# Attention stage of a three-stage layer: tiles written out without a loop, and another order on TensorE

**Trace summary.** How to read it: one execution, slowest core, us unless ns; L and a number is a source line. 1 busy time by engine, 2 the same in 40 slices (tenths; PEclk the granted TensorE clock), 3 DMA queues, 4 the chain that set the end, 5 groups by cost and what they waited for, 6 DMA issues and landing times. The chain is left out here.

```text
span 2103.5 us, 46275 instructions
## 1 busy us (share of the span) xinstructions
PE 1618.4 (77%) x14384; PEld 1295.0 (62%) x14385; DVE 1453.0 (69%) x4222; ACT 822.6 (39%) x1554; POOL 915.6 (44%) x1293
## 2 busy tenths in 40 slices
PE   2675999999972777767767767777258899999983
PEld 2564899999951454544544535545156799999972
DVE  6574555445486499979979979999957655455474
ACT  4553544444431333323333333333152344444431
POOL 1266322222074666656656656666201622222065
PEclk9987999999975999999999999999559999999997
DMA  9400223322252688777777777888524022212135
GB/s 205 166 1 24 73 90 99 100 90 95 78 170 68 160 216 208 191 184 198 198 184 192 204 179 191 210 207 210 118 68 198 26 61 65 65 60 65 46 96 150
DMA packets 214638, 273.89 MB, mean 130 GB/s; under 512 B 78672, under 2 KB 194128, under 8 KB 210128
## 3 DMA queue, kind: packets, MB, share of 16 engines
q1 hardware_dynamic: 200720, 234.65, 41.8%
q0 software_dynamic: 13760, 37.26, 6.5%
HBM read 149.70 MB, written 122.16 MB: 129 GB/s over the span
## 5 line engine op out<-in xcount | busy, mean ns | idle before, releaser
L458 PE MATMUL psum<-work,expert_weights 128*128 128x256 f16 x5280 | 634.7, 279 | 34.0 <-DVE work L872 27.7
L458 PEld LDWEIGHTS psum<-work,expert_weights 128*128 (+1 forms) x5280 | 526.0, 100 | 109.8 <-issue 18.5
L1195 PE MATMUL psum<-gate_weights,work 128*128 128x272 f16 (+1 forms) x3840 | 457.0, 273 | 139.1 <-ACT expert_weights L1330 58.0
L1195 PEld LDWEIGHTS psum<-gate_weights,work 128*128 128x128 f16 x3840 | 338.0, 100 | 218.7 <-ACT expert_weights L1330 121.2
L986 POOL DMA_INDIRECT work<-token_rows,tokens_of_slots x156 | 147.7, 947 | 467.3 <-PE psum L383 440.2
L870 DVE SCALAR_TENSOR_TENSOR work<-work,psum 128x512 f32<-128x512 f32 x220 | 151.1, 687 | 289.1 <-ACT work L651 288.8
L1330 ACT ACTIVATE expert_weights<-psum 128x544 f32<-128x544 f32 x256 | 159.8, 624 | 463.6 <-PE psum L1228 463.6
L473 PE MATMUL psum<-expert_weights,work 128*128 (+1 forms) x2640 | 326.6, 274 | 6.5 <-DVE work L878 6.5
L473 PEld LDWEIGHTS psum<-expert_weights,work 128*128 128x128 f16 x2640 | 254.6, 98 | 36.2 <-issue 5.9
L878 DVE TENSOR_TENSOR work<-work 128x512 f16<-128x512 f32 x220 | 159.2, 724 | 165.7 <-ACT work L658 165.7
L658 ACT ACTIVATE work<-work 128x512 f16<-128x512 f32 x220 | 138.5, 630 | 337.8 <-DVE work L872 337.6
(11 more groups left out here) (153 smaller groups left out, 1445.4 us busy)
## 6 DMA issues: line engine op xcount, KB each, us to landing
gates<-expert_weights SPq DMA_DIRECT2D x128, 576.0 KB, 5.1
expert_weights<-gates SPq DMA_DIRECT2D x128, 576.0 KB, 7.4
slot_outputs<-gate_weights SPq DMA_DIRECT2D x78, 256.0 KB, 2.1
expert_weights<-in_w SPq DMA_DIRECT2D x18, 512.0 KB, 10.9
split_weights<-expert_weights SPq DMA_DIRECT2D x18, 512.0 KB, 2.8
expert_weights<-split_weights SPq DMA_DIRECT2D x1, 9216.0 KB, 37.5
token_rows<-gate_weights SPq DMA_DIRECT2D x2, 4096.0 KB, 14.8
expert_weights<-in_W_a SPq DMA_DIRECT2D x17, 256.0 KB, 4.3
```

The source lines that it names most:

```text
L458: last = pe.matmul(ps[:, h, c * ITEM:(c + 1) * ITEM], g.wf[:, bass.ds(wbase + off, P)], xt[par][:, lx, k], start=(i == 0), stop=(i == 5))
L1195: last = pe.matmul(out, left[:, l, k], right[r][:, k], start=(i == 0), stop=(i == 5))
```

**Starting point.**

- time, median of 3 runs: 2108.07 us (2106.67 to 2108.54)
- profiled execution, its own time: 2105.3 us
- its span in the trace: 2103.5 us
- granted TensorE clock, mean: 0.926
- TensorE busy (matmul): 1618.4 us, 77%
- VectorE busy: 1453.0 us, 69%
- ScalarE busy: 822.6 us, 39%
- GpSimd busy: 915.6 us, 44%

**Task.**

```python
def attention(x, norm_w, W_v, W_a, W_out):
    h = rmsnorm(x, norm_w)
    v = (h @ W_v.T).reshape(B, T, H, M)
    gate_logits = (h @ W_a.T).reshape(B, T, H, M, M + 1)
    gates = softmax(gate_logits, axis=-1)
    a0, A = gates[..., 0], gates[..., 1:]
    def step(state, t):                     # one after the other, T steps
        new = einsum('bhij,bhj->bhi', A[:, t], state) + a0[:, t] * v[:, t]
        return new, new
    _, ys = scan(step, zeros(B, H, M), arange(T))
    return x + ys.reshape(B, T, D) @ W_out.T
```

**Change tried.**

- The loop over tiles is gone: all 36 passes are written out, on every engine, so tile numbers are constants.
- Slots: pair j of tile `it` uses slot (8 it + j) mod 3, as before, but the last two pairs of a tile are no longer finished inside its own pass: their turned maxima, subtraction and exponentials run in the first two pairs of the next pass.
- TensorE's order in pair j: turned maxima of the pair two back; the waits for the slot; then the first head's logits, the subtraction of the pair two back, the second head's logits. Where the pair has a product beside it (j = 1, 2, 4, 7), that product runs first, then the subtraction, then both heads' logits. Before, the order was: product beside, both heads' logits, subtraction of the pair two back, turned maxima of the pair one back.
- The logits are signalled by head, not by pair, and VectorE waits for each head. ScalarE copies a pair's maxima right before that pair's exponentials; its copies of the turned output move behind the exponentials of the last pair of the tile before.

```diff
--- before.py
+++ after.py
@@ -1107,17 +1107,16 @@
 
         def iterations(eng, body):
 
-            for it in range(LAG_A):
-                body(it, it // 2, it % 2, turn_of(it))
-            with eng.Fori(0, (TILES - 2 * LAG_A) // 6) as q:
-                for u in range(LAG_A, LAG_A + 6):
-                    body(6 * q + u, 3 * q + u // 2, u % 2, turn_of(u))
-            for it in range(TILES - LAG_A, TILES + LAG_A):
-                body(it, it // 2, it % 2, turn_of(it))
-
-        def turn_of(it):
-
-            return PAIRS_OF_HEADS * it % 3
+            for it in range(TILES + LAG_A):
+                body(it, it // 2, it % 2)
+
+        def slot(it, j):
+
+            return (PAIRS_OF_HEADS * it + j) % 3
+
+        def last_user(j):
+
+            return (0, j - 3) if j >= 3 else (1, j - 3 + PAIRS_OF_HEADS)
 
         def on(it, lag):
 
@@ -1146,7 +1145,7 @@
                              g.g_dram[kpar][4 * j:4 * j + 4].rearrange("h (b t) c -> (h b) (t c)", b=BATCH)
                              ).then_inc(g_in[kpar], 16)
 
-            def body(it, q, par, rot):
+            def body(it, q, par):
                 kpar = 1 - par
                 kept_now = count(it - 2)
                 written = count(16 * (it - LAG_O) + 16)
@@ -1198,22 +1197,22 @@
 
             def slot_free(it, j):
 
-                if not (early(it, 1) and j < 3):
-                    pe.wait_ge(ex_ok, PAIRS_OF_HEADS * it + j - 2)
-                if j == 2 and on(it, LAG_A):
-                    pe.wait_ge(ot_full, it - LAG_A + 1)
-                if j == 4:
-                    pe.wait_ge(v_sb, it + 1)
-                if j == 5 and ahead(it):
-                    pe.wait_ge(ht_full, it + 2)
-                if j == 7 and on(it, LAG_A):
-                    pe.wait_ge(o_sb, it - LAG_A + 1)
-
-            def logits(par, j, r):
-                for s in range(2):
-                    h = 2 * j + s
-                    last = product(lp[r][:, s, 0:GATE], ht[par], [x[:, :, h * GATE:(h + 1) * GATE] for x in wa])
-                last.then_inc(l_ps, 1)
+                back, i = last_user(j)
+                if early(it, back):
+                    return
+                pe.wait_ge(ex_ok, PAIRS_OF_HEADS * (it - back) + i + 1)
+                if i == 1:
+                    pe.wait_ge(v_sb, it - back + 1)
+                if i == 2 and ahead(it - back):
+                    pe.wait_ge(ht_full, it - back + 2)
+                if i == 4 and on(it - back, LAG_A):
+                    pe.wait_ge(o_sb, it - back - LAG_A + 1)
+                if i == 7 and on(it - back, LAG_O):
+                    pe.wait_ge(ot_full, it - back - LAG_O + 1)
+
+            def logits(par, j, s, r):
+                h = 2 * j + s
+                product(lp[r][:, s, 0:GATE], ht[par], [x[:, :, h * GATE:(h + 1) * GATE] for x in wa]).then_inc(l_ps, 1)
 
             def turn_maxima(it, j, r):
                 pe.wait_ge(mx_ok, HEADS * it + 2 * j + 2)
@@ -1231,7 +1230,7 @@
 
             pe.wait_ge(ident_b_ok, 1)
             pe.wait_ge(spread_ok, 1)
-            h_transpose(0, 0, 2)
+            h_transpose(0, 0, slot(-1, 7))
 
             def values(par, r):
                 for c in range(KD):
@@ -1250,37 +1249,50 @@
                     last = product(beside[r][:, c], ot, [x[:, :, c * P:(c + 1) * P] for x in wo])
                 last.then_inc(o_ok, 1)
 
-            def body(it, q, par, rot):
+            def beside_product(it, j, par, r):
+
+                if j == 1 and on(it, 0):
+                    values(par, r)
+                elif j == 2 and on(it, 0) and ahead(it):
+                    h_transpose(it + 1, 1 - par, r)
+                elif j == 4 and on(it, LAG_A):
+                    out_product(it, r)
+                elif j == 7 and on(it, LAG_O):
+                    out_transpose(it, r)
+                else:
+                    return False
+                return True
+
+            def body(it, q, par):
                 for j in range(PAIRS_OF_HEADS):
+                    r = slot(it, j)
+                    i = (j - 2) % PAIRS_OF_HEADS
+                    of = it - 1 if j < 2 else it
+                    subtracting = 0 <= of < TILES
+                    if subtracting:
+                        turn_maxima(of, i, slot(of, i))
                     if on(it, 0):
                         slot_free(it, j)
                     elif j == 4:
                         pe.wait_ge(ex_ok, PAIRS_OF_HEADS * TILES)
+                        pe.wait_ge(ot_full, it - LAG_A + 1)
                     elif j == 7 and on(it, LAG_O):
                         pe.wait_ge(o_sb, it - LAG_A + 1)
                     if j == 0 and on(it, 0):
                         pe.wait_ge(ht_lo, it + 1)
-                    r = (rot + j) % 3
-                    if j == 1 and on(it, 0):
-                        values(par, r)
-                    if j == 2 and on(it, 0) and ahead(it):
-                        h_transpose(it + 1, 1 - par, r)
-                    if j == 4 and on(it, LAG_A):
-                        out_product(it, r)
-                    if j == 7 and on(it, LAG_O):
-                        out_transpose(it, r)
-                    if on(it, 0):
-                        logits(par, j, r)
-                    if j == 0 and on(it, 1):
-                        subtract(it - 1, PAIRS_OF_HEADS - 1, (rot + 2) % 3)
-                    if on(it, 0):
-                        if j >= 2:
-                            subtract(it, j - 2, (r + 1) % 3)
-                        if j >= 1:
-                            turn_maxima(it, j - 1, (r + 2) % 3)
-                if on(it, 0):
-                    subtract(it, PAIRS_OF_HEADS - 2, (rot + PAIRS_OF_HEADS - 2) % 3)
-                    turn_maxima(it, PAIRS_OF_HEADS - 1, (rot + PAIRS_OF_HEADS - 1) % 3)
+                    if beside_product(it, j, par, r):
+                        if subtracting:
+                            subtract(of, i, slot(of, i))
+                        if on(it, 0):
+                            logits(par, j, 0, r)
+                            logits(par, j, 1, r)
+                    else:
+                        if on(it, 0):
+                            logits(par, j, 0, r)
+                        if subtracting:
+                            subtract(of, i, slot(of, i))
+                        if on(it, 0):
+                            logits(par, j, 1, r)
 
             iterations(pe, body)
 
@@ -1297,7 +1309,7 @@
             def h_columns(k, par, r):
                 act.wait_ge(ht_ps, k + 1)
                 if not early(k, 2):
-                    act.wait_ge(l_ps, PAIRS_OF_HEADS * (k - 1))
+                    act.wait_ge(l_ps, HEADS * (k - 1))
                 act.activation(ht[par][:, 0], beside[r], ACT.Copy)
                 if not early(k, 1):
                     act.wait_ge(ht_lo, k)
@@ -1320,7 +1332,7 @@
             for k in range(2):
                 h_row(k, k)
                 x_self(k)
-            h_columns(0, 0, 2)
+            h_columns(0, 0, slot(-1, 7))
 
             def exponential(it, par, j, uses, r):
 
@@ -1355,30 +1367,27 @@
                     act.wait_ge(x_add, k)
                 act.activation(halves(out_rows), beside[r], ACT.Copy, scale=1.0 / WS).then_inc(o_sb, 1)
 
-            def body(it, q, par, rot):
-                if on(it, 1):
-                    exponential(it - 1, 1 - par, PAIRS_OF_HEADS - 1, q - (1 if par == 0 else 0), (rot + 2) % 3)
-                if on(it, LAG_A):
-                    out_columns(it - LAG_A, (rot + 2) % 3)
+            def body(it, q, par):
                 for j in range(PAIRS_OF_HEADS):
-                    r = (rot + j - 2) % 3
-                    if on(it, 0):
-                        if j >= 2:
-                            exponential(it, par, j - 2, q, r)
-                        if j >= 1:
-                            copy_maxima(it, j - 1, (r + 1) % 3)
-                        if j == 3:
-                            values(it, par, r)
-                        if j == 4 and ahead(it):
-                            h_columns(it + 1, 1 - par, r)
-                        if j == 5 and (not isinstance(it, int) or it + 2 < TILES):
-                            h_row(it + 2, par)
-                            x_self(it + 2)
+                    i = (j - 2) % PAIRS_OF_HEADS
+                    r = slot(it - 1 if j < 2 else it, i)
+                    if j < 2 and on(it, 1):
+                        copy_maxima(it - 1, i, r)
+                        exponential(it - 1, 1 - par, i, q - (1 if par == 0 else 0), r)
+                    if j == 1 and on(it, LAG_A):
+                        out_columns(it - LAG_A, r)
+                    if j >= 2 and on(it, 0):
+                        copy_maxima(it, i, r)
+                        exponential(it, par, i, q, r)
+                    if j == 3 and on(it, 0):
+                        values(it, par, r)
+                    if j == 4 and on(it, 0) and ahead(it):
```

(16 more changed lines are left out.)

**Estimate beforehand.** The prediction took VectorE to bound the attention. From 2108 us it took 27 us for the jumps and a net 5 us for the new order, giving 2076 us; it predicted 2077 us, range 2062 to 2091 us.

**After the run.** Faster: a run takes 4.8% less time than it did.

The changed kernel takes 2006.67 us (median of 4, 2004.15 to 2009.04) against 2107.37 us for the kernel before on the same chip: a ratio of 0.952, 95% interval 0.951 to 0.954, 101 us faster. The range on record, 2062 to 2091 us, ended 55 us above that.

What follows compares the result with a forecast made beforehand.

Steps and rivals of the forecast that it cites:

- The jumps: Loop's three jumps back: breaks in VectorE's busy time, all taken as removed by writing the tiles out, -27 us.
- VectorE's pace: Inside the attention: VectorE sets the pace, busy 24.02 of 25 us, a tile taking about 24 us of it.
- The new order: On TensorE: can save VectorE's wait for logits, 0.6 us a tile, 14 us at most over 24 tiles; net -5 us.
- The late gate group: At a tile's end: the last gate group goes to its DMAs later, by an estimated 1 us.
- worst case: Last gate group's DRAM trip without slack: 2.23 us in each of 28 tiles, 62 us, about 2143 us; slower 0.05.

**Why the prediction was wrong.**

The main cause of the 101 us: in the looped attention VectorE, the engine that sets the pace, ran a scan step in 1.45 to 1.48 us where 1.36 us was possible, stood still at three jumps, and as soon as its steps are fast it waits for TensorE under the old order. Writing the tiles out removes the first two, the new order the third. Of the 95.5 us by which the scan's 32 tiles became shorter, 53 us are 24 looped tiles at 2.2 us each (24.3 to 22.1 us), 28 us the jumps, 6 us other looped tiles that took more than 24.3 us, and 8 us the tiles that were written out already. Alone, writing out took 48 us off (2060.2 us) and the new order with the loop kept took 61 us off (2047.2 us); together 101 us, with 8 us counted in both. The forecast was 2077 us (its terms add up to 2076 us).

- **The jumps.** The prediction took the breaks in VectorE's busy time at the three jumps of the loop, 27 us, as removed. That was right in size: the six tiles at the jumps took 28 us more than six undisturbed ones, and with the tiles written out and nothing else changed no tile shows a break. The cause was read only in part: the prediction saw it in 7.99 us in which TensorE waited for issue. In the kernel before VectorE stood still three times at each jump, here at the third (start, us, idle time before and what ended it; where it was issue, VectorE waited for nothing that the trace shows):

```profile
1231.28 0.42 DVE L1541 TENSOR_TENSOR expert_weights<-expert_weights,psum 128x256 f32<-128x256 f32 x1 [3.14 <-issue]
...
1233.44 0.42 DVE L1506 COPY work<-psum 128x256 f32<-128x256 f32 x1 [1.57 <-issue]
...
1239.36 0.44 DVE L1487 TENSOR_REDUCE work<-psum 128x16 bf16<-128x272 f32 x1 [4.82 <-PE psum L1195]
```

  Over the three jumps that is 16.7 us for issue and 11.2 us for logits. TensorE made these after a pause of its own of 7.6 to 8.0 us, and behind it at the lower of its clock's two levels (granted 0.50, 1.2 GHz, from 1230.3 to 1240.5 us): the first pair took 2.90 us, against 1.55 us at the higher (granted 1.00). With the new order and the loop kept, the jumps cost 17 us in place of 28 us, and VectorE's wait for logits at them is 0.4 to 1.1 us.

  The Trainium skill, page "Runtime: NRT & Kernel Launch", section "Instruction fetch mechanics", says that a taken branch whose target isn't in the sequencer's window stops execution until it has been fetched. The trace agrees: with the loop put back on VectorE alone, VectorE stood still for issue 2.9 us and 1.7 us at a jump, and code that runs straight on shows neither. That it was a fetch which held it is not shown by a run.

- **The step that failed: VectorE's pace.** The prediction read VectorE as the bound, busy 24.02 of 25 us, and took its pace, some 24 us a tile, as what its work needs. With the tiles written out and the new order a tile takes 22.1 us. Busy time can't show that, because operations on VectorE overlap: the five of a step last 1.71 us by themselves and fit into 1.36 us. Stretched to 1.47 us they still cover it. The counts show it. Two windows of 16 us in the kernel before, away from the ends of tiles, the first in a written-out tile and the second in a looped one (us; busy time and instructions of TensorE, weight loads, VectorE, ScalarE, GpSimd; clock; DMA share; GB/s):

```profile
726.00:742.00 16.00, 11.77 (x89) 7.71 (x89) 15.59 (x60) 6.01 (x16) 10.18 (x19) 1.00 0.92 222
1134.00:1150.00 16.00, 11.41 (x90) 7.42 (x90) 15.62 (x56) 6.40 (x17) 10.22 (x17) 1.00 0.95 213
```

  VectorE is busy 15.59 and 15.62 us, with 60 operations and with 56. The kernel before held its own measure in the tiles that were written out, with steps of 1.36 us. At 0.11 us a step, 16 steps and 24 looped tiles, the steps are worth up to 42 us, and the prediction had none of it. Writing out alone did not bring all of that: its 48 us are 28 us of jumps and 20 us of the rest, since under the old order the faster steps wait for logits.

- **What made the step long.** The last product of a step waits for two counters. In the loop the value of the second wait is computed by a register operation, and the first wait, for the sum just ahead, stood on that operation, so it started 38 ns after the sum's end and held up the product behind it. In the written-out code it is the other way round: a separate semaphore instruction carries the second wait, for the reciprocal, which is long over, and the product waits for the sum. With the two waits swapped in the kernel before, and nothing else, the looped steps fell to 1.36 to 1.38 us at as many register operations, and the steps of the written-out tiles rose from 1.36 to 1.43 us, since there the separate semaphore instruction took over the wait for the sum. That kernel gained 8 us only (2100.1 us), as two more steps of each looped tile now waited for logits. So it is where the last wait stands that costs, not the loop's arithmetic. The Trainium skill, page "Perfetto Trace Analysis", section "Sequencer Loop", says that engine instructions go into a queue and wait there, while control instructions are executed by the sequencer itself. The trace agrees: with a long-finished wait on the control instruction it ran 409 to 497 ns ahead of the product (at 104 or 16 ns after the sum's start, the product at 513), and with the open wait on it 66 to 85 ns.

- **The new order.** The prediction gave it 14 us at most, from VectorE's wait for logits in the looped tiles, and 5 us net. With the tiles written out it is worth 53.5 us: 2060.2 us with the old order, 2006.7 us with the new. The wait was small only because VectorE was slow. At 1.36 us a step the old order held VectorE back three times a tile for 0.5 to 0.6 us, and a tile took 23.85 us instead of 22.1 us. The prediction priced the wait at VectorE's old pace. With the loop kept the new order did more than the waits: in four of a round's six tiles a semaphore wait that is over early stood in place of the register operation, and the steps fell to 1.38 us; why it did was not tried.

- **What in the new order does it.** Putting the last pairs over into the next pass alone, with the old order, took 2099.8 us with the tiles written out, 40 us more than the old order with its break at a tile's end (2060.2 us). There TensorE waits for ScalarE's exponential right behind the subtraction. In the changed kernel it waits for nothing but VectorE's maxima, and VectorE's list of waits is empty from 850 to 1350 us. Whether it is the subtraction between two heads' logits, the maxima turned a pair later or the wait by head was not taken apart, so which of the three is needed stays open.

- **The late gate group.** The prediction feared that the last gates of a tile reach their DMAs late, and in its worst case 62 us of waits, 2.23 us in each of 28 tiles. It read the 2.23 us of a timeline row as the values product. The row holds that product and a pair's logits as well, here by form (matmuls, busy us, mean ns):

```profile
L1195 PE MATMUL psum<-gate_weights,work 128*128 128x272 f16 x12 | 1.6, 279 | 0.0
L1195 PE MATMUL psum<-gate_weights,work 128*128 128x128 f16 x12 | 0.8, 220 | 0.0
```

  Only the second, the values with 0.8 us, stands ahead of the subtraction in the new order. The delay did not reach the scan, whose first product reads the gates; its row on the page after:

```profile
L1549 DVE TENSOR_TENSOR expert_weights<-expert_weights,psum 128x256 f32<-128x256 f32 x512 | 209.3, 409 | 4.2 <-DMA expert_weights<-gates 4.1
```

  The 4.1 us stand ahead of the first tile, and no later tile waited for its gates.

**What to carry to other kernels.**

Where the engine that sets the pace is near full by busy time, count its operations in a window as well, and compare the looped stretch with the same code outside the loop: the difference is what the loop costs beside its jumps. Where an instruction waits for two counters, see in the records which of the two waits stands on the separate instruction ahead of it, and let that be the one that is over first. Here it was the first as written in the loop and the second in written-out code, so the same order of the two was good in one and bad in the other: look again whenever code moves into a loop or out of one. A wait that is small beside a slow engine has to be priced at the pace that this engine will have after the change.

**What the runs showed of the hardware.**

- An open wait on a separate instruction just ahead of an operation on VectorE costs that operation and the next: with a register operation about 0.11 us a step (from 1.36 us to 1.45 or 1.48 us), with a semaphore instruction 0.07 us (1.36 to 1.43 us).
- About four register operations a step in the loop, with the open wait on the operation that needs it, cost at most 0.02 us (1.36 to 1.38 us).
- A jump back held VectorE for 4.5 to 4.6 us in two pieces, about 2.9 and 1.7 us, when it alone looped. TensorE paused 7.6 to 8.0 us at a jump of the kernel before, and made the next pair of logits in 2.90 us in place of 1.55 us, at a granted clock of 0.50.
